# Attention scores contracted over 97 or 128 rows, the block-mask maxima placed a step earlier, and the queries loaded from ScalarE's queue

### Which function is being tuned?

```python
h = _layernorm(x, axis=-1) * (1 + ca) + sa
latent = x @ Wc_down
q = (latent @ Wq_up).reshape(B, T, 16, 8)
kv = latent @ Wkv_up
k, v = kv[..., :8], kv[..., 8:]
att = jnp.einsum('bthd,bsd->bhts', q, k) * 8 ** -0.5
att = jax.nn.softmax(jnp.where(causal, att, -jnp.inf), axis=-1)
y = jnp.einsum('bhts,bsd->bthd', att, v).reshape(B, T, 128)
x = x + ga * (y @ Wc_proj)
# then: a routed feed-forward layer (8 experts, top 1024 tokens of each),
# windowed attention (windows of 64) and a gated feed-forward layer
```

### Which lines change?

- Scores contract 97 rows (before 75) or, on diagonal blocks, 128 (before 107). The limit rows move from rows 75 to 106 to rows 96 to 127; rows 75 to 95 of `Q` are cleared by VectorE (`clear`, a memset over 64 rows by 4,096 float32, three times), and those of `K` by the rows of `KC` that are zero. The fill of blocks above the diagonal contracts 128 rows instead of one.
- The projections hT, k, q, v of batch n+2 are made at steps 0 to 3 (before 1 to 4); the maxima of batch n+1 begin at step 8 of the batch before (before: 9) and end at step 6 (before 7), and the transposed maxima and their stores and loads follow at step 6 (before 7).
- ScalarE takes q out of PSUM as float32 first, which frees the bank, and rounds from SBUF; before, the bank was freed by VectorE's subtraction behind ScalarE's rounding.
- The three loads of `Q` from `d_q` are issued by ScalarE at step 4, after a wait for the store; SyncE no longer waits for it.
- The limit rows of the three buffers are loaded at three places, each with a semaphore of its own; the first batches' maxima wait for them.

```diff
--- before.py
+++ after.py
@@ -41,7 +41,7 @@
 NPR = PARTS * PARTS * DH
 KM = NPR + PARTS
 QW = 32
-KQ = KM + QW
+KF = P - QW + 1
 QB = 3
 NSTEP = 10
 STEPS = [(g, i) for g in range(NT) for i in range(g + 1)]
@@ -66,11 +66,13 @@
 
 GROUPS = max_groups()
 NGRP = len(GROUPS)
-HEAD_STEPS, BODY_STEPS = 1, 8
+HEAD_STEPS, BODY_STEPS = 2, 7
 
 SLOTS = 4
 MX_REST = 2
 NRING = 3
+LIMIT_ROWS = [(-2, 1), (-2, 7), (-1, 2)]
+QIN = 16 * 2 * PARTS
 
 
 def spread_groups():
@@ -116,8 +118,8 @@
 
 
 
-MISC0 = {1: [("hT", 2)], 2: [("k", 2)], 3: [("q", 2)], 4: [("v", 2)], 6: [("h2", -2)],
-         7: [("lg", -2), ("m", 1)], 8: [("pj", -1)]}
+MISC0 = {0: [("hT", 2)], 1: [("k", 2)], 2: [("q", 2)], 3: [("v", 2)], 6: [("h2", -2), ("m", 1)],
+         7: [("lg", -2)], 8: [("pj", -1)]}
 LEAD, TAIL = 2, 1
 MIDDLE = 2
 LB = NB - 1
@@ -243,7 +245,7 @@
     w1 = sbm("w1", [P, NE, DI])
     w2 = sbm("w2", [P, NE, NC_DI, D])
     b1T = sbm("b1T", [P, NE, NC_DI])
-    KC = sb0("KC", [PARTS + QW, T], BF16)
+    KC = sb0("KC", [P - NPR, T], BF16)
     QC = sb0("QC", [QW, T], BF16)
     maskQ = sb0("maskQ", [P, QW], BF16)
     cT = sb0("cT", [P, 2, NB])
@@ -302,7 +304,8 @@
     s_w, s_wqkv, s_wrest = sem("weights_loaded"), sem("qkv_weights_loaded"), sem("other_weights_loaded")
     s_eye, s_modT = sem("masks_ready"), sem("mod_columns_done")
     s_mq = sem("block_mask_ready")
-    s_kc = sem("limit_rows_loaded")
+    s_qz = sem("zero_rows_cleared")
+    s_kc = [sem(f"limit_rows_loaded{i}") for i in range(QB)]
     s_lw = sem("late_weights_loaded")
     s_phase = sem("phase_done")
     s_downT, s_downT_cp, s_fold, s_fold_cp = (sem("w_down_transposed"), sem("w_down_copied"), sem("w_folded"),
@@ -401,7 +404,6 @@
             g, i = STEPS[s]
             if b == 0 and s == 0 and half == 0:
                 pe.wait_ge(s_modR, 2)
-                pe.wait_ge(s_kc, 32 * QB)
             if s == 0 and half == 0:
                 pe.wait_ge(DS[f"m_in{b % 2}"], 48 * (b // 2 + 1))
             t2 = 2 * (NSTEP * b + s) + half
@@ -414,10 +416,10 @@
                     o = QW * kt
                     out_ = ps_s[half][o:o + QW, 512 * c:512 * c + 512]
                     if i == g and kt > j:
-                        last = nc.tensor.matmul(out_, maskT[0:1, QW:2 * QW], bc(identb[0:1, 0:1], [1, 512]),
+                        last = nc.tensor.matmul(out_, maskT[:, QW:2 * QW], bc(identb[:, 0:1], [P, 512]),
                                                 start=True, stop=True, tile_position=(0, o))
                     else:
-                        r = KQ if i == g and kt == j else KM
+                        r = P if i == g and kt == j else KF
                         last = nc.tensor.matmul(out_, k_[0:r, P * i + o:P * i + o + QW],
                                                 q_[0:r, :, P * g + QW * j:P * g + QW * j + QW],
                                                 start=True, stop=True, tile_position=(0, o))
@@ -447,7 +449,9 @@
                 G = NGRP * b + k
                 w = QW * (j + 1)
                 if k == 0:
-                    pe.wait_ge(DS[f"q_in{b % 2}"], 96 * (b // 2 + 1))
+                    pe.wait_ge(DS[f"q_in{b % 2}"], QIN * (b // 2 + 1))
+                    if b < QB:
+                        pe.wait_ge(s_kc[b], 32)
                 if G == 0:
                     pe.wait_ge(s_mq, 1)
                 acquire(("max", G))
@@ -605,7 +609,10 @@
                 full((kind, b))
                 if b >= 1:
                     act.wait_ge(DS[f"q_st{(b - 1) % 2}"], 16 * PARTS * ((b - 1) // 2 + 1))
-                nc.scalar.activation(qs[:, 0, :], m[:, :], ACT.Copy).then_inc(S["q1_rdy"], 1)
+                    act.wait_ge(S["q3_rdy"], b)
+                nc.scalar.activation(qr[:, :], m[:, :], ACT.Copy).then_inc(S["misc_free"], 1)
+                act.wait_ge(S["misc_free"], M0.full((kind, b)))
+                nc.scalar.activation(qs[:, 0, :], qr[:, :], ACT.Copy).then_inc(S["q1_rdy"], 1)
             elif kind == "k":
                 full((kind, b))
                 if b >= 1:
@@ -646,6 +653,16 @@
                         y_out(NT * b + g)
                 for kind, b in misc_at(n, s):
                     misc(kind, b)
+                b = n + 2
+                if 0 <= b < NB and s == 4:
+                    par = b % 2
+                    act.wait_ge(DS[f"q_st{par}"], 48 * (b // 2 + 1))
+                    if b < QB:
+                        act.wait_ge(s_qz, b + 1)
+                    for c in range(PARTS):
+                        act.dma_start(Q[b % QB][24 * c:24 * c + 24].rearrange("r h q -> r (h q)"),
+                                      bass.AP(d_q[par].tensor, 0, [[NH * T, PARTS * DH], [1, NH * T]])
+                                      ).then_inc(DS[f"q_in{par}"], 16)
                 if (s == 8 and 0 <= n - 2 < LB - 2) or (n, s) in ((LB, 5), (NB, 0)):
                     b = n - 2
                     act.wait_ge(S["misc_free"], M0.full(("lg", b)))
@@ -659,6 +676,9 @@
     def vector_part(dve):
         def lk(ins):
             link(dve, s_dve, ins)
+
+        def clear(q):
+            nc.vector.memset(q[P - 2 * QW:P - QW, :, :].rearrange("r h q -> r (h q)").bitcast(F32), 0.0).then_inc(s_qz, 1)
 
         nc.vector.memset(neghalf[:, :], -0.5)
         nc.vector.memset(zrow[:, :], 0.0)
@@ -723,10 +743,7 @@
             m = ring[R0.place[kind, b]]
             if kind == "q":
                 dve.wait_ge(S["q1_rdy"], b + 1)
-                if b >= 1:
-                    dve.wait_ge(S["q3_rdy"], b)
-                nc.vector.tensor_tensor(qr[:, :], m[:, :], qs[:, 0, :], ALU.subtract).then_inc(S["misc_free"], 1)
-                free((kind, b))
+                lk(nc.vector.tensor_tensor(qr[:, :], qr[:, :], qs[:, 0, :], ALU.subtract))
                 nc.vector.tensor_copy(qs[:, 1, :], qr[:, :]).then_inc(S["q2_rdy"], 1)
             elif kind == "k":
                 dve.wait_ge(S["k1_rdy"], b + 1)
@@ -855,11 +872,12 @@
                                                 ring[R0.place["max", G]][:, 0:len(cs) * w].rearrange("p (x w) -> p x w", w=w),
                                                 AX_X, ALU.max).then_inc(S["red_done"], 1)
                 b = n + 2 if n == -LEAD and s == 0 else n + 3
-                if 0 <= b < NB and (s == 9 or b == 0):
+                if 0 <= b < NB and (s == 8 or b == 0):
                     dve.wait_ge(s_x[min(b, 2)], 16 if b < 2 else 16 * (NB - 2))
                     norm_stats(X[:, NT * b:NT * b + NT, :], stat, mv[b % 2], S["mv_rdy"])
                     if b == 0:
                         modulation_columns()
+                        clear(Q[0])
                 b = n - 2
                 if 0 <= b < LB - 1 and s == 0:
                     dve.wait_ge(S["misc_free"], M0.full(("pj", b)))
@@ -916,7 +934,9 @@
                     last_gates(1)
                 if n == -2 and s == 5:
                     block_mask()
+                    clear(Q[1])
                     modulation_rows()
+                    clear(Q[2])
                 b = n - 2
                 if 0 <= b < LB - 2 and s == 9:
                     gates(b, 0, NT, tab).then_inc(S["tab_rdy"], 1)
@@ -939,7 +959,7 @@
         lk(nc.gpsimd.memset(KC[:, :], 0.0))
         lk(nc.gpsimd.affine_select(out=KC[:, :].rearrange("r (a x) -> r a x", x=QW),
                                    in_=KC[:, :].rearrange("r (a x) -> r a x", x=QW), compare_op=ALU.not_equal, fill=-BIG,
-                                   base=-PARTS, pattern=[[0, NQB], [-1, QW]], channel_multiplier=1))
+                                   base=NPR + 1 - KF, pattern=[[0, NQB], [-1, QW]], channel_multiplier=1))
         lk(nc.gpsimd.memset(KC[0:PARTS, :], -1.0))
         lk(nc.gpsimd.memset(QC[:, :], 1.0))
         lk(nc.gpsimd.affine_select(out=QC[:, :].rearrange("r (a x) -> r a x", x=QW),
@@ -989,10 +1009,10 @@
                         lk(nc.gpsimd.affine_select(out=onehot[:, :, :], in_=onehot[:, :, :], compare_op=ALU.not_equal, fill=1.0,
                                                    base=0, pattern=[[-1, NB], [0, P]], channel_multiplier=1))
                 b = n + 2
-                if 0 <= b < NB and s == 2:
+                if 0 <= b < NB and s == 1:
                     pool.wait_ge(S["k2_rdy"], b + 1)
                     nc.gpsimd.tensor_tensor(ks[:, 2, :], kr[:, :], ks[:, 1, :], ALU.subtract).then_inc(S["k3_rdy"], 1)
-                if 0 <= b < NB and s == 3:
+                if 0 <= b < NB and s == 2:
                     pool.wait_ge(S["q2_rdy"], b + 1)
                     nc.gpsimd.tensor_tensor(qs[:, 2, :], qr[:, :], qs[:, 1, :], ALU.subtract).then_inc(S["q3_rdy"], 1)
                 b = n - 2
@@ -1086,11 +1106,11 @@
                     sp.dma_start(r.rearrange("h (a q) -> (h a) q", q=64), rc[:, :]).then_inc(DS["r_st"], 16)
                     sp.wait_ge(DS["r_st"], 16 * (b + 1))
                     sp.dma_start(rl[:, :], bass.AP(r.tensor, 0, [[T, NH], [0, DH], [1, T]])).then_inc(DS["rl_in"], 16)
-                if n == -1 and s == 0:
```

(20 more changed lines are left out.)

### Where does the old version spend its time?

One profiled execution on the slowest core, in us unless ns is written; L12 is line 12 of the kernel. 1 busy time (PEld: TensorE's weight loads), 2 busy tenths in 40 slices (PEclk: granted clock), 3 DMA queues, 4 the chain that ended last, 5 costly groups with the idle time before them and its releaser, 6 DMA issues.

```text
span 952.7 us, 22934 instructions
## 1 busy us (share of the span) xinstructions
PE 801.5 (84%) x9158; PEld 405.7 (43%) x9158; DVE 553.2 (58%) x1503; ACT 449.8 (47%) x726; POOL 399.6 (42%) x531
## 2 busy tenths in 40 slices
PE   4577988898989899988688999988985778999887
PEld 3223333334343334424334444443433445666555
DVE  2574656656666565715577533330248758888875
ACT  1003545435454455655232433333324858888663
POOL 5101012323232230321000688878755569886423
PEclk9656979869797788989599998887995989999999
DMA  5730343244344123122300133333330011111111
GB/s 138 132 71 9 89 131 86 52 97 139 95 79 97 47 71 90 44 56 74 115 0 1 48 43 45 45 43 44 33 44 23 6 26 26 24 35 24 24 28 34
DMA packets 73838, 54.98 MB, mean 58 GB/s; under 512 B 23677, under 2 KB 66734, under 8 KB 73134
## 3 DMA queue, kind: packets, MB, share of 16 engines
q1 hardware_dynamic: 63878, 45.96, 19.8%
q0 software_dynamic: 9856, 7.58, 6.1%
HBM read 31.76 MB, written 18.23 MB: 52 GB/s over the span
## 4 chain that ended last, share of the span: by engine, by line
PE 49%; DVE 15%; POOL 12%; DMA 9%; issue 7%; ACT 3%; SPq 3%; POOLq 1%; DVEq 0%; ACTq 0%
POOL d_acc L1354 7%; PE bank L458 7%; PE ps_s L421 7%; PE bank L437 7%; DVE MX L854 3%; PE b1ps L2048 3%; PE ps_s L417 3%; DMA Q<-d_m 3%; PE b1ps L2059 3%; POOL XG L1344 3%; DMA d_m<-ms 2%; PE ps_o L1558 2%; PE b1ps L2072 2%; PE ps_h L1546 2%; DVE R L1450 1%
## 5 line engine op out<-in xcount | busy, mean ns | idle before, releaser
L854 DVE TENSOR_REDUCE MX<-bank 128x1 f32<-128x320 f32 (+13 forms) x352 | 185.7, 565 | 120.3 <-PE bank L465 119.4
L639 ACT ACTIVATE PR<-ps_s 128x1024 f32<-128x1024 f32 x160 | 160.4, 1023 | 169.5 <-PE ps_s L417 98.3
L458 PE MATMUL bank<-K,Q 72*32 72x32 bf16 (+15 forms) x2048 | 128.7, 330 | 31.7 <-DMA Q<-d_q 15.3
L421 PE MATMUL ps_s<-Q,K 75*32 75x512 bf16 (+1 forms) x1088 | 118.1, 423 | 16.2 <-DMA Q<-d_m 16.1
L458 PEld LDWEIGHTS bank<-K,Q 72*32 72x32 bf16 x2048 | 51.3, 109 | 113.4 <-issue 34.1
L437 PE MATMUL bank<-PR,VE 128*32 128x512 f32 x640 | 97.9, 693 | 0.0
L1354 POOL DMA_INDIRECT d_acc<-Y,idx x56 | 87.6, 1565 | 20.4 <-issue 16.5
L1558 PE MATMUL ps_o<-H,w 128*128 128x512 f32 x176 | 89.6, 660 | 0.0
L1344 POOL DMA_INDIRECT XG<-d_tab,idx x56 | 53.8, 961 | 78.6 <-DVE idx L1459 62.1
L1678 ACT ACTIVATE H<-ps_h,b1T 128x512 f32<-128x512 f32 x88 | 60.4, 687 | 42.3 <-PE ps_h L1546 39.9
L465 PE MATMUL bank<-maskQ,identb 128*32 128x32 bf16 (+3 forms) x1408 | 74.6, 207 | 0.0
(11 more groups left out here) (344 smaller groups left out, 1403.3 us busy)
## 6 DMA issues: line engine op xcount, KB each, us to landing
Q<-d_q SPq DMA_DIRECT2D x24, 384.0 KB
d_q<-qs SPq DMA_DIRECT2D x24, 128.0 KB, 2.4
X<-L_attn_x SPq DMA_DIRECT2D x8, 256.0 KB, 4.9
w<-L_ffn_W SPq DMA_DIRECT2D x8, 256.0 KB, 4.0
d_acc<-zrow SPq DMA_DIRECT2D x1, 2048.0 KB, 9.5
w<-L_ffn_W SPq DMA_DIRECT2D x1, 2048.0 KB, 9.6
AC<-d_acc SPq DMA_DIRECT2D x8, 256.0 KB, 2.9
d_y<-ysb SPq DMA_DIRECT2D x112, 18.0 KB
```

What stands on the lines that cost most here:

```text
L421: last = nc.tensor.matmul(out_, k_[0:r, P * i + o:P * i + o + QW], q_[0:r, :, P * g + QW * j:P * g + QW * j + QW], start=True, stop=True, ...
L458: nc.tensor.matmul(mx[o:o + QW, x * w:(x + 1) * w], Q[b % QB][0:NPR, 4 * c + hh, QW * j:QW * j + QW], K[b % QB][0:NPR, 0:w], start=(x == 0 ...
L639: nc.scalar.activation(by_head.rearrange("p h (c x) -> p c h x", x=QW), ps_s[half][:, :].rearrange("p (c h x) -> p c h x", c=2, x=QW), ACT ...
L854: nc.vector.tensor_reduce(MX[b % 2][:, c:c + len(cs)], ring[R0.place["max", G]][:, 0:len(cs) * w].rearrange("p (x w) -> p x w", w=w), AX_X ...
```

### How fast was the old version?

| | |
|---|---|
| median of 3 runs | 953.27 us (951.02 to 957.5) |
| the profiled execution | 954.41 us, span 952.7 us |
| granted TensorE clock, mean of the span | 0.875 |
| busy, whole span | PE 84%, VectorE 58%, ScalarE 47%, GpSimd 42% |
| chain that ended last, by engine | PE 49%, VectorE 15%, GpSimd 12%, DMA 9%, issue 7% |

### What was expected?

The prediction took TensorE's path to bound the attention (80 to 440 us, busy 328 of 360 us). Its terms summed as 953 - 14 - 5 - 2 - 15 + 5 = 922 us, range 896 to 946.

### Faster or slower?

The kernel now needs 4.5% less time.

The changed kernel takes 911.74 us (median of 4 runs, 905.31 to 915.89) against 954.14 us before (951.02 to 957.5): ratio 0.9549, 95% interval 0.9477 to 0.9621. The profiled execution took 915.89 us, with a span of 914.1 us and a mean granted clock of 0.887. In each of the two sets of seven runs of the kernel before that stand beside the experiments one run (965.91 and 964.09 us) was slow; it is in the medians and ranges given there and not in the ratios.

A forecast was written before the change was run, and what follows sets the result against it.

The forecast's parts named there:

- the maxima's load: Attention: each batch's scores wait 16.1 us for row maxima; one step put between removes nearly all, -14 us.
- the bank of q: Attention: waits of 10.1 us for the PSUM bank holding q; ScalarE frees it without VectorE, -5 us.
- the first queries' load: First batch: at most 8.8 us of waiting for the queries; less limit-row traffic beside their load, -2 us.
- the clock: Attention: fewer idle gaps and a fuller array in scores and fills cut TensorE's 101 us at 1.2 GHz, -15 us.
- ScalarE's longer queue: ScalarE, each batch: one more copy and three DMA issues behind a store's wait delay some exponentials, +5 us.
- the added rows are free in themselves: TensorE's products: 107 rows and 1 row by 512 columns take 0.39 us alike, so added rows cost nothing.

### Why the sum came out near, and which step of it failed

The prediction gave 922 us with a range of 896 to 946, from four gains (the maxima's load 14 us, the bank of q 5, the first queries' load 2, the clock 15) and one cost (ScalarE's longer queue 5). The changed kernel took 911.74 us. That this lies in the range is luck in good part: the largest term was missing from the sum, and the others were not worth what they were given. The main cause of the gain is the fill of the blocks above the diagonal, which no longer holds up the products beside it: alone it took the kernel from 958.68 to 924.41 us.

**The step that failed: "the added rows are free in themselves", taken to mean that no row count changes the time.** It was read from the durations of single products, 0.39 us for 107 rows and for 1 row. The main cause of the gain stood in the starts beside those durations: the 1-row fill above the diagonal started 0.31 us after its 107-row neighbour in the kernel before, where products of like rows in different column strips start together and four of them take 0.21 us. Filling over 128 rows instead of one, with nothing else changed, took the kernel from 958.68 to 924.41 us, 34 us where the whole change gave 42. Putting the fill back to one row in the changed kernel took it from 911.74 to 937.09 us. The account at full clock: (1.28 + 0.86) - (0.45 + 0.44) = 1.25 us in each of 32 diagonal steps, 40 us, or about 0.21 us for each of the six places in a step where the row count changed. With the fill alone the attention stretch became 39.8 us shorter, but not by this alone: its granted clock was 0.90 against 0.86, and TensorE's idle time grew from 32.3 to 45.3 us.

So the words of the step hold and the use made of it does not: by going on durations alone it gave the fill's change from 1 to 128 rows no term in the sum. The rows themselves cost nothing that can be seen: a score product takes 0.38 to 0.40 us at full clock with 75, 97 or 128 rows. The three memsets that clear the added rows are over 32 rows each (64 to 95) and took 3.47 us each, all before 40 us; the first score starts at 79.3 us against 79.0.

The single row is not what matters: with the fill over 64 rows, 64 beside 75 still started 0.32 us apart, while 75, 97 and 107 rows each overlapped with 128. The page "TensorEngine Tiling (Array Packing)" of the Trainium skill, section "Key Properties", says that changing the tiling mode, not merely the tile, drains the engine; its section "Available Configurations" lists modes of 32, 64 and 128 rows. The traces agree where they reach: 1 against 75 rows and 64 against 75 rows are boundaries, each some 0.32 us from start to start; 1 against 64 was not tried.

**The wait of each batch's scores for the load of its row maxima, a gain of 14 us from one step more between the two.** Most of the wait went as forecast, and the time did not follow. It fell from 16.1 to 5.6 us in the change, and from 23.0 to 2.5 us where the steps were moved on top of the wide fill; but that kernel took 926.08 us against 924.41 us without the move. The queries' load was then waited for 14.0 us instead of 5.8, and the output projection 9.5 us for the reciprocals' load. A step earlier for one chain put SyncE's queries' load (1.15 MB) ahead of a small store in the same queue: with the loads on SyncE in the changed kernel, that store was waited out 9.7 us (145.43 to 155.13), against 1.5 us in the kernel before (149.35 to 150.82). In the kernel with the wide fill and the moved steps alone it was 8.7 us (149.69 to 158.39).

**ScalarE issuing the queries' loads, a cost of 5 us.** The wait was there, the sign is likely wrong. ScalarE had no exponential to show for up to 5.79 us around these loads, and TensorE waited 9.8 us for exponentials in all:

```profile
146.33 1.13 ACTq L663 DMA_DIRECT2D Q<-d_q  x3
147.56 1.94 ACT L646 ACTIVATE PR<-ps_s 128x1024 f32<-128x1024 f32 x2 [5.79 <-issue]
```

But with the loads put back on SyncE the kernel took 923.84 us, 12 us more. The waits for exponentials fell to 0.8 us, and those for the output projection's input (13.5 us against none) and for the queries' load (11.3 us against 4.2), all from 79 to 400 us, grew by more. That the move to ScalarE gained is likely and not proved: the intervals of the two ratios overlap. The move also put the load behind the store in time (146.33 against 143.68 us) and not only into another queue; which of the two freed SyncE was not separated. The page "DMA: Bandwidth & Descriptors", section "Issuing engines are not separate DMA queues", of the Trainium skill says that DMAs of all issuing engines share the same 16 DMA engines and that a second issuer saves sequencer time alone. The trace agrees in part: the reciprocals' load landed about 14 us after their store's issue with either queue (143.68 us to GpSimd's product with them at 157.67 in the changed kernel, 145.43 to 159.48 with SyncE), while SyncE itself was held for 2.8 us instead of 9.7.

**The PSUM bank that holds q, freed by ScalarE and no longer behind VectorE, a gain of 5 us.** The wait of 10.1 us went; waits for the banks of v (7.1 us) and of the projection's sum (4.6 us) came, which were 0.9 us and none before. No run separated this part.

**The first queries' load, a gain of 2 us from less limit-row traffic beside it.** Nothing: it is waited for 9.6 us, against 8.8, and the first score starts at 79.3 us, against 79.0. Most of the traffic was still beside it: the first queries' load was issued at 25.63 us, and the limit rows of two of the three buffers between 23.93 and 28.32 us (before: at 25.31, and all three from 26.48 to 31.25).

**The clock, a gain of 15 us from fewer idle gaps and a fuller array.** The size was near, and neither reason is borne out. The time at 1.2 GHz fell from 102 to 51 us. The prediction compared two spans of the kernel before, 3.30 us at full clock and 5.55 at half, so 41% less; by that rate 51 us are worth about 21 us, an estimate. The two spans hold unequal work, though. A group of eight score products alone starts 0.43 us ahead of the next group at full clock (188.93 to 189.36) and 0.81 at half (208.31 to 209.12), which would make it 24 us. The idle time grew, from 32.3 to 42.0 us. Wider scores alone are not the cause: with scores over 75 rows the kernel took 912.25 us at a granted clock of 0.92. Nor is the wide fill alone: with a 1-row fill in the changed kernel the clock was 0.92 as well. No run had both narrow beside the other parts. And wide rows did not keep the clock up: with the loads on SyncE it was 0.89. The kernel before had 0.90 with the fill over 128 rows and 0.91 with it over 64, so a part of the fill's 34 us may be clock. Each of these clocks is that of one profile; what raised it stays open.

**The sum as the traces have it.** As an estimate for the attention stretch: 40 us from the starts in the diagonal steps and 21 us from the clock, less 10 us of more idle time, make 51 us, where the two profiles differ by 48.3. The same working for the other parts without the wide fill, where the stretch became 26.8 us shorter, gives 20 us of clock (0.92 against 0.86) and 5 us less idle: most of what they bring is clock.

**The parts do not add up, and why.** The fill gave 34 us alone and 25 us on top of the rest; the rest gave 20 to 22 us alone and 9 to 13 us on top of the fill (by the ratios 0.9645 and 0.9549, and by the times 924.41 and 911.74). With faster steps the same DMA chains had less time to hide in: the maxima's wait grew from 16.1 to 23.0 us when the fill alone was made wide.

**Behind the attention some of it was given back.** The last score comes 48.0 us earlier (444.2 to 396.2), the first product of the gathered rows 40.2 us (536.9 to 496.7), the end of the span 38.6 us. In between ScalarE sat in waits for which the profile of the changed kernel names no releaser, in code that the change leaves as it was:

```profile
ACT YD L1706 <- remote: 14.2, 2, 7.9
...
ACT XT L1685 <- remote: 13.2, 3, 5.6
```

and TensorE waited 10.7 us for the copy of `XT` behind them. (Of the 13.2 us on `XT`, 3.0 lie here and the rest behind 560 us.) The one profile of the kernel before has none of these, the profiles of the experiments have 14 to 20 us of them on the copy of `XT`. Their cause was not found.

### What carries over to other kernels?

Where small products are packed side by side in column strips, read the distance between their starts and not their durations: here one product of 1 or 64 rows beside products of 75 or more started some 0.32 us away from them, a loss of about 0.2 us at each border between the two kinds; widening it with rows that multiply by zero took the loss away at no visible cost. Before moving a chain a step earlier, look at what it will then stand in front of in its DMA queue: a large load ahead of a small store that someone waits for turned a gain of 20 us in one wait into none in the whole. Measure the parts on top of each other, as waits that were hidden come out when the work shrinks.

### What did the hardware show that was not expected?

- At 2.4 GHz a 512-column product over 64 rows or 1 row started 0.32 us after one over 75 or 97 rows, and so did the return, where a group of four products that overlap takes 0.21 to 0.23 us; at 1.2 GHz the border was 0.54 us (124.11 to 124.65 in the kernel before), against 0.41 us for a group.
- Products of 75, 97 and 107 rows each overlapped with products of 128 rows, 0.01 us from start to start, and 75 or 97 rows gave the same time and the same granted clock of 0.92.
